# The staged relu output of a recommendation kernel in PSUM instead of SBUF

### What is the reference?

```
x = numerical_input                              # 2048 x 13
for w, b in bot_params:                          # 13 -> 512 -> 256 -> 128
    x = relu(x @ w.T + b)
emb = vmap(lambda tbl, idx: tbl[idx])(emb_tables, categorical_inputs.T)
concat = concatenate([x[:, None, :], transpose(emb, (1, 0, 2))], axis=1)   # 2048 x 27 x 128
inter = einsum('bnd,bmd->bnm', concat, concat)
y = concatenate([x, inter[:, ti, tj], pad], axis=1)      # strict lower triangle, 480 columns in all
for w, b in top_params[:-1]:                     # 480 -> 1024 -> 1024 -> 512 -> 256
    y = relu(y @ w.T + b)
return y @ w.T + b                               # 256 -> 1
```

### Which lines change?

`staged`, two halves of 128 partitions x 512 fp32, is allocated in PSUM, where it takes two banks, and no longer in SBUF. `tp`, `gp` and `mp` hold two banks each as before. The instructions, their order, their shapes and their semaphores are the same.

```diff
@@ -305,7 +305,6 @@
         A = sb("A", [P, 32, TILE // 2], F32R)
         B = sb("B", [P, 16, TILE // 2], F32R)
-        staged = sb("staged", [P, 2, TILE], F32)
         bottom_out = sb("bottom_out", [P, BATCH], F32)
@@ -320,6 +319,7 @@
         tp = ctx.enter_context(nc.psum_tensor("tp", [P, 2, 512], F32))
         gp = ctx.enter_context(nc.psum_tensor("gp", [P, 2, 2 * GROUPS, ITEM_PITCH], F32))
         mp = ctx.enter_context(nc.psum_tensor("mp", [P, 2, 512], F32))
+        staged = ctx.enter_context(nc.psum_tensor("staged", [P, 2, TILE], F32))
```

### What did one profiled run look like?

One profiled execution on the slowest core, in us unless ns is written; L12 is line 12 of the kernel. 1 busy time (PEld: TensorE's weight loads), 2 busy tenths in 40 slices (PEclk: granted clock), 3 DMA queues, 4 the chain that ended last, 5 costly groups with the idle time before them and its releaser, 6 DMA issues.

```text
span 625.4 us, 18643 instructions
## 1 busy us (share of the span) xinstructions
PE 581.2 (93%) x8168; PEld 541.2 (87%) x8168; DVE 234.6 (38%) x621; ACT 220.6 (35%) x468; POOL 410.3 (66%) x425
## 2 busy tenths in 40 slices
PE   1887759799999999999999999999999999999997
PEld 0556539789899999999899999999999999998997
DVE  4463432444442234333432334223422343234322
ACT  4796523334343224321432234222422143213211
POOL 6777777777777777777777777777777777400000
PEclk9998957979999999999999999999999999999999
DMA  4453692479847993599539971998179945983490
GB/s 124 136 149 85 188 349 52 140 265 387 330 149 250 323 324 121 186 318 326 190 114 329 317 263 54 312 334 318 55 242 334 295 152 164 323 276 135 147 373 21
DMA packets 30724, 139.94 MB, mean 224 GB/s; under 512 B 8851, under 2 KB 9107, under 8 KB 18355
## 3 DMA queue, kind: packets, MB, share of 16 engines
q1 hardware_dynamic: 17332, 111.46, 49.3%
q0 software_dynamic: 13312, 27.29, 15.3%
HBM read 126.12 MB, written 12.59 MB: 222 GB/s over the span
## 4 chain that ended last, share of the span: by engine, by line
PE 74%; POOL 15%; issue 5%; DMA 2%; DVE 2%; ACT 1%; ACTq 0%; POOLq 0%
PE mp L705 21%; PE mp L706 19%; PE mp L707 19%; POOL G L435 15%; PE gp L809 7%; PE tp L793 5%; DMA G<-tables,idx_all 2%; PE tp L821 2%; PE tp L832 1%; ACT staged L517 1%; DVE B L589 1%; DVE B L604 0%; POOL E L417 0%; DVE A L589 0%; DVE A L604 0%
## 5 line engine op out<-in xcount | busy, mean ns | idle before, releaser
L435 POOL DMA_INDIRECT G<-tables,idx_all x416 | 407.6, 980 | 129.3 <-issue 122.3
L517 ACT ACTIVATE staged<-mp,biases 128x256 f32<-128x256 f32 (+1 forms) x200 | 100.5, 502 | 298.0 <-PE mp L707 296.6
L565 ACT ACTIVATE E<-tp 128x512 f32<-128x512 f32 (+1 forms) x128 | 66.8, 522 | 63.5 <-PE tp L793 63.5
L604 DVE CAST B<-staged 128x256 fp32r<-128x256 f32 x80 | 24.7, 308 | 167.4 <-ACT staged L517 167.4
L793 PE MATMUL tp<-ident,G 128*128 128x128 f32 x416 | 69.9, 282 | 17.7 <-DMA G<-tables,idx_all 16.8
L705 PE MATMUL mp<-B,W 128*128 128x256 f32 (+2 forms) x272 | 82.3, 303 | 1.9 <-ACT staged L517 0.9
L706 PE MATMUL mp<-B,W 128*128 128x256 f32 (+2 forms) x272 | 77.1, 283 | 0.0
L707 PE MATMUL mp<-B,W 128*128 128x256 f32 (+2 forms) x272 | 77.0, 283 | 0.0
L705 PE MATMUL mp<-A 128*128 128x256 f32 x256 | 76.9, 301 | 0.0
L604 DVE CAST A<-staged 128x256 fp32r<-128x256 f32 x96 | 30.4, 316 | 122.3 <-ACT staged L517 121.2
L705 PE MATMUL mp<-A,Wring 128*128 128x256 f32 x256 | 75.9, 297 | 0.0
(11 more groups left out here) (84 smaller groups left out, 1107.6 us busy)
## 6 DMA issues: line engine op xcount, KB each, us to landing
Wring<-w_split SPq DMA_DIRECT2D x42, 1024.0 KB
A<-w_split SPq DMA_DIRECT2D x42, 1024.0 KB
G<-tables,idx_all POOLq DMA_INDIRECT x416
raw<-wstream SPq DMA_DIRECT2D x12, 512.0 KB, 6.4
w_split<-Wring SPq DMA_DIRECT2D x6, 1024.0 KB, 7.2
w_split<-A SPq DMA_DIRECT2D x6, 1024.0 KB, 8.0
raw<-wt SPq DMA_DIRECT2D x5, 512.0 KB, 3.8
raw<-xt SPq DMA_DIRECT2D x2, 384.0 KB, 4.5
```

The lines of the kernel that those rows point to most:

```text
L435: pool.indirect_dma_start(loaded(U, j), None, tables, bass.IndirectOffsetOnAxis(idx_all[:, at:at + 1], 0)).then_inc(gathered[U % 2][k], 16)
L517: last = act.activation(staged[:, (ns - 1) % 2, 0:w], mp[:, mp_bank(st), 0:w], ACT.Relu, bias=biases[:, col:col + 1])
L565: act.activation(dst, src, ACT.Copy).then_inc(tp_act, 1)
L604: dve.tensor_copy(hi[:, 0:w], whole).then_inc(h_hi, 1)
```

### How fast was the old version?

| | |
|---|---|
| time, median of 3 (lowest to highest) | 626.16 us (624.55 to 626.57) |
| the profiled execution: time, span | 627.2 us, 625.4 us |
| TensorE matmul busy | 581.2 us, 93% |
| VectorE busy | 234.6 us, 38% |
| ScalarE busy | 220.6 us, 35% |
| GpSimd busy | 410.3 us, 66% |
| chain that ended last, share of the span | PE 74%, POOL 15%, issue 5%, DMA 2%, DVE 2%, ACT 1% |
| TensorE busy, 0 to 60 us / 60 to 130 / 130 to 200 / 200 to 600 | 39.5 / 52.2 / 68.95 / 398.8 us |
| granted TensorE clock in the same stretches | 0.97 / 0.82 / 0.98 / 1.00 |

### Did it help?

Run time went down by 0.63%.

The kernel with `staged` in PSUM takes 622.41 us (median of 19), the kernel before 626.40 (19 executions beside it): ratio 0.9937, 95% interval 0.9924 to 0.9949. That is 4.0 us or 0.63% faster, with the same instructions in the same order on each engine. One of the 19, 788.83 us at a granted clock of 0.66, ran in a slow state and is left out of the ratio. The forecast was 627.0 us, no change, and a range from 625.2. The profiled execution took 620.55 us, the fastest of the 19, and its span is 618.8; the profiled one before took 627.2, above its median. So the two profiles stand further apart (6.6 us) than the medians (4.0).

The account below looks back on a forecast made before the run. The prediction took TensorE to bound the kernel from about 130 us to the end. Nine crossings at +0.13 us for the copy and -0.03 for ScalarE's write sum to +0.9 us, giving 627.0 us, range 625.2 to 629.0.

Parts of the forecast that it names:

- From about 130 us to the end TensorE bounds the kernel; the staged tile matters only where it waits for the split.: From 130 us TensorE is busy almost without a gap; the split's length is paid only at crossings, 0.45 us each.
- The copy's cost, +0.13 us, and ScalarE's, -0.03.: Per crossing: VectorE's 256-column rounding copy goes from 0.30 to 0.43 us; ScalarE's write of staged gets 0.03 us shorter.
- nine such crossings, +0.9 us: Eight waits of TensorE for the split plus one between layers in the last segment: 9 x (0.13 - 0.03) us.
- The subtract should not move.: VectorE's subtract for the low part keeps its time; with a PSUM operand of the same shape it takes 422 ns.
- The strongest way to the other side: ScalarE's write into PSUM saves some 0.2 us per block; nine crossings give back 0.6 us, 625.5 us; no own chance.
- A gain of over 0.3%: The whole kernel gets faster by over 0.3%; chance 0.06.
- The rival of 630 us: TensorE or VectorE is slowed by more engines on PSUM, 630 us; slower by over 0.3% had chance 0.25.

### Why was the prediction wrong?

The main cause of the measured gain: a subtract on VectorE that reads both operands from SBUF holds up a GpSimd gather instruction that begins while it runs, and with one operand in PSUM it does not. Up to about 148 us TensorE waits for gathered rows, so gathers issued earlier start the whole kernel's work earlier. With 24 extra subtracts on VectorE that read both operands from SBUF the changed kernel took 625.62 us, and with one of the two operands in PSUM, at equal work, 621.53; with nearly all gathers left out, `staged` in SBUF and in PSUM took 605.12 and 605.37. (`staged` is the tile into which ScalarE writes a relu output; VectorE then copies it rounded, the high part, and subtracts that from it, the low part. A crossing is the way from ScalarE's write to the end of that subtract, where TensorE has nothing else to do.)

- **"From about 130 us to the end TensorE bounds the kernel; the staged tile matters only where it waits for the split."** The first half held from about 148 us on; until then the chain that ended last still ran through gathers. The second half is the step that failed. It priced an operand by the engine that reads it and by the engine that waits for the result, and put at nothing what the same read does to a third engine: gathers that began under such subtracts lost 9.9 us before and none after. It also left out the first 130 us, although GpSimd made up 15% of the chain that ended last, nearly all of it ahead of 148 us, TensorE was busy for 39.5 of the first 60 us and 52.2 of the next 70, and TensorE had no slack later to take a delay up (busy for 398.8 of the 400 us from 200 us on).
- **The size of what was missed.** In the profile before 14 gathers of the first 100 us began under a subtract of `staged` and lost 4.6 us, and 3 more lost 0.5 us by 142 us; after the change none lost anything to one. The 81st gather began 4.6 us sooner, and the last transposes that waited for gathered rows began 5.1 us sooner (148.44 and 143.30 us). The measured gain is 4.0 us. After that TensorE never waited for a gather in either profile, so the other nearly 5 us that gathers lost to subtracts of `staged`, later in the span, cost nothing that shows. Sizes from one profile each carry some luck of how gathers and subtracts fell: with PSUM for the segments alone, where the bottom MLP's subtracts are as before, the same loss was 1.9 us and not 4.6.
- **The copy's cost, +0.13 us, and ScalarE's, -0.03.** Right, the second by luck: it was assumed without a row. The rounding copy went from 0.30 to 0.44 us in the chain, ScalarE's write from 0.49 to 0.46, one crossing from 1.27 to 1.37 us. The Trainium skill, VectorE: DVE Perf Modes, section "Why PSUM operands drop a tier", has fp32 copies at the single rate with a PSUM operand; 295 ns in the median before and 425 after for 256 columns agree. The sum of nine such crossings, +0.9 us, counted the waits for low parts in `B` alone. With those in `A`, TensorE's weight loads waited 11 times for 4.8 us from 130 us on before, and 16 times for 6.7 us after. Neither size is seen as a time by itself: without gathers the medians differ by 0.25 us.
- **"The subtract should not move."** Right for its own duration, 426 and 424 ns, and this is why the effect was easy to miss: the group of the instruction whose operand moved shows no change at all, and the gain stands in the group of another engine, 980 to 953 ns for a gather.
- **The strongest way to the other side** named ScalarE's write as what might gain 0.2 us per block. It gained 0.03. A gain of over 0.3% was given a chance of 0.06, and for the wrong reason. The rival of 630 us, engines slowed by more of them on PSUM, did not show: the subtract that already read PSUM took 422 ns before and 414 after.

The wait also touches TensorE's granted clock. Before, TensorE stood idle for 4.8 us, waiting for rows, until 126.3 us, and the clock was granted at 0.63 and 0.68 in the two stretches from 124 us, so part of that time ran at the lower level of 1.2 GHz; after, it waited 1.6 us there and kept 1.00. TensorE by stretch: us, busy (count), granted clock, DMA share, GB/s. Before:

```profile
119.00:124.00 5.00, 2.54 (x22) 1.00 0.85 243
124.00:129.00 5.00, 2.67 (x13) 0.63 0.92 333
129.00:134.00 5.00, 5.00 (x90) 0.68 0.57 202
```

After:

```profile
119.00:124.00 5.00, 5.00 (x99) 1.00 0.95 345
124.00:129.00 5.00, 3.44 (x30) 1.00 0.94 356
129.00:134.00 5.00, 4.95 (x100) 1.00 1.01 402
```

The third stretch alone is worth an estimated 1.6 us (5 us at 0.68 of the clock with TensorE always busy, 5 x 0.32). It may be part of why the same matmuls were busy for 3.0 us less after, and of why these two profiles stand 6.6 us apart where the medians stand 4.0; that it happens in each execution is not shown.

What stays open is the share of the segments' splits. With PSUM for the bottom MLP alone the kernel took 622.94 us against 626.05, with PSUM for the segments alone 624.65, where no gain was expected. The chain before runs through gathers until 148 us, so subtracts of the first segment can have part in it, but one profile does not separate this from how gathers and subtracts happened to fall.

### What carries over to other kernels?

While GpSimd issues gathers that something waits for, look at their longest instruction and not at their mean, and at what VectorE runs where one begins. Here an intermediate from which VectorE subtracts an SBUF tile was better kept in PSUM, in two free banks, by 4.0 us of 626, although the copy beside it got 0.13 us longer; with nearly no gathers the same move gained nothing.

### What did the runs show of the hardware?

- A gather instruction (0.95 us alone) that began under a subtract with two SBUF operands took longer by what was left of the subtract less 0.13 us: 0.29 for 0.42 left, 0.39 for 0.51. The longest, at 67.78 us, took 1.45 us, with 0.63 us of the subtract left. This fits 48 of the 49 in the kernel before to 0.01 us. In the other one the two began within 0.04 us of each other; there the gather kept 0.95 us and the subtract took 0.49 us instead of 0.43 (in the kernel with extra subtracts in SBUF, 0.74 and 0.75 us instead of 0.69). A subtract that began later in a gather kept its time and did not lengthen the gather, and 52 gathers that began under one with a PSUM operand stayed at 0.95. The Trainium skill, SBUF — State Buffer, section "SBUF: two separate sides", has a pair of ports shared by VectorE and GpSimd, locked for a whole instruction, by a two-input instruction in SBUF only against a GpSimd one that reads SBUF. The gather reads its indices from SBUF (`idx_all`). By that rule the gather has to wait, and the trace agrees; that the subtract should wait for all of a gather begun before it the trace does not bear out: the subtract at 99.38 us began 0.35 us into a gather and took its usual 0.43 us.
- The rounding copy out of SBUF met the gathers too, and both sides paid. It took between 0.28 and 0.55 us, and with nearly no gathers 0.294 in the mean. The 27 of 176 that took over 0.31 us had begun 0.51 to 0.75 us into a gather (21) or 0.01 to 0.04 us ahead of one (6); those that began 0.02 to 0.50 us into one kept 0.28 to 0.30. A gather that began under such a copy took up to 0.08 us longer. Out of PSUM the copy took 0.42 to 0.43 us in all 176 cases and no gather got longer under one. The 96 into `A` (ns, shortest/median/longest; then first and last start in us):

```profile
L604 DVE CAST A<-staged x96: 424/425/427, 97.0 to 611.5; 128x256 fp32r<-128x256 f32 x96
```

- ScalarE's write of 128x256 took 448 ns into PSUM and 475 into SBUF, of 128x512 676 and 702. The Trainium skill, ScalarE: Activation LUTs, section "Step-by-step: what each stage is for", calls PSUM the faster target; the runs agree, at 26 to 27 ns.
